# Query and key rows copied inside SBUF from permuted projections, and the second x loaded at the opening

## The edit

The query and key columns of the weight are loaded to a buffer of their own (the space of `x_res`) and ScalarE writes them to `w_qkv` with the columns of each tile permuted, so that a projection comes out in the order of partitions (row, head). The parts are then copied within SBUF to `q_rows` and `k_rows`, twelve copies of 128 KB per tile, in the order in which the parts are made; the DRAM tensor `qk_parts`, its stores and its reads are gone. The raw `w_q2` is loaded to the space of `x1`. In the opening the load of the second x is issued ahead of the copies, and ScalarE fills the ones of `k_rows` after the split instead of first. In each iteration the store of x2 goes ahead of the context keys' copies.

```diff
@@ -35,7 +35,7 @@
 SHIFT_ROWS = SPLIT_ROWS + 2
 
 
-STACKS = ((2, 0, 3), (0, 1, 2), (5, 2, 1))
+PAIRED = ((0, 0), (0, 1), (0, 2), (1, 0), (1, 1), (2, 0))
 EPS = 1e-5
 QK_SCALE = HD ** -0.5
 GROUP = 4
@@ -66,6 +66,11 @@
 def group_heads(g):
 
     return range(GROUP * g, GROUP * g + GROUP)
+
+
+def rows_of(part, side):
+
+    return [row for row, pair in enumerate(PAIRED) if pair[side] == part]
 
 
 def wait_apart(eng, passed, sem, value):
@@ -162,7 +167,6 @@
 
         x_in = sb("x_in", [P, TILES, D])
         x_res = sb("x_res", [P, TILES, D])
-        w_raw = x_res
         stats = sb("stats", [P, TILES, 6])
         moments = sb("moments", [P, TILES, 2])
         veps = sb("veps", [P, TILES])
@@ -198,6 +202,8 @@
         oT2 = sb("oT2", [P, KD, S])
         xT2 = oT2
         x1 = sb("x1", [P, TILES, D])
+        w_qk_raw = x_res[:, :, :].rearrange("p c d -> p (c d)").rearrange("p (k n) -> p k n", k=KD)
+        w_q2_raw = x1
         ctx_in = sb("ctx_in", [2 * CTX, D])
         mask_in = sb("mask_in", [P, TILES, CTX], I32)
         mask_add = sb("mask_add", [P, TILES, 2, CTX], BF16)
@@ -244,8 +250,8 @@
         part_mid = signal("part_mid", 4)
         part_lo = signal("part_lo", 4)
 
-        qk_stored = [signal(f"qk_stored_{tile}", 16 * 6) for tile in range(KD)]
-        rows_loaded = [signal(f"rows_loaded_{tile}", 16 * 2 * len(STACKS)) for tile in range(KD)]
+        w_qk_set = signal("w_qk_set", 0)
+        rows_loaded = [signal(f"rows_loaded_{tile}", 16 * 2 * PARTS) for tile in range(KD)]
         v_ready = signal("v_ready", 2)
         vprefix_loaded = signal("vprefix_loaded", 16 * GROUP)
         max_full = signal("max_full", SCORE_MAX, MAX_AHEAD)
@@ -388,15 +394,16 @@
                 load_x(0)
 
                 sp.dma_start(identf[:, :], t["c_identity"]).then_inc(first_loaded.sem, 16)
-                for k in range(KD):
-                    sp.dma_start(w_qkv[:, k, :], t["w_qkvT"][k * P:(k + 1) * P, :]).then_inc(first_loaded.sem, 16)
+                sp.dma_start(w_qk_raw, t["w_qkvT"][:, 0:2 * D].rearrange("(k p) n -> p k n", p=P)).then_inc(first_loaded.sem, 16)
+                sp.dma_start(w_qkv[:, :, 2 * D:3 * D], t["w_qkvT"][:, 2 * D:3 * D].rearrange("(k p) n -> p k n", p=P)
+                             ).then_inc(first_loaded.sem, 16)
...
-                for dst, src in ((w_out, "w_outT"), (w_raw, "w_q2T"), (w_k2, "w_k2T"), (w_v2, "w_v2T"), (w_o2, "w_o2T")):
+                for dst, src in ((w_out, "w_outT"), (w_q2_raw, "w_q2T"), (w_k2, "w_k2T"), (w_v2, "w_v2T"), (w_o2, "w_o2T")):
                     const(dst[:, 0:KD, :], t[src].rearrange("(k p) n -> p k n", p=P))
...
-                def stack_rows(dst, src, repeat, loaded):
-
-                    dst = dst.rearrange("p h s -> p (h s)")
-                    for block_, part, count in STACKS:
-                        if repeat:
-                            run = src[part].rearrange("r h s -> r (h s)").unsqueeze(1).broadcast_to([HD, count, dst.shape[-1]])
-                        else:
-                            run = src[0:count].rearrange("x r h s -> r x (h s)")
-                        sp.dma_start(dst[block_ * HD:(block_ + count) * HD, :], run).then_inc(loaded.sem, 16)
-
-                def store_front(n, tile):
-
-                    heads = slice(8 * tile, 8 * tile + 8)
-                    for part, sig in enumerate((part_hi, part_mid, part_lo)):
-                        for side in range(2):
-                            sp.wait_ge(sig.sem, sig.next(n, 2 * tile + side + 1))
-                            store_part(t["qk_parts"][side, part, :, heads, :], parts[:, part, 2 * tile + side, :],
-                                       qk_stored[tile])
-
                 def stack_front(n, tile):
 
                     heads = slice(8 * tile, 8 * tile + 8)
                     if not (isinstance(n, int) and n == -1):
 
                         wait_apart(sp, sp_passed, exp_full.sem, exp_full.count(n, exp_window(n, GROUPS // KD * (tile + 1) - 1) + 9))
-                    sp.wait_ge(qk_stored[tile].sem, qk_stored[tile].next(n, 16 * 6))
-                    stack_rows(q_rows[:, heads, :], t["qk_parts"][0, :, :, heads, :], True, rows_loaded[tile])
-                    stack_rows(k_rows[:, heads, :], t["qk_parts"][1, :, :, heads, :], False, rows_loaded[tile])
-
-                def stack_context_queries(n, tile, parts_):
+                    for part, sig in enumerate((part_hi, part_mid, part_lo)):
+                        for side, rows in enumerate((q_rows, k_rows)):
+                            sp.wait_ge(sig.sem, sig.next(n, 2 * tile + side + 1))
+                            for row in rows_of(part, side):
+                                sp.dma_start(rows[row:SPLIT_ROWS:PARTS, heads, :],
+                                             parts[:, part, 2 * tile + side, :]).then_inc(rows_loaded[tile].sem, 16)
+
+                def stack_context_queries(n, tile):
 
                     heads = slice(8 * tile, 8 * tile + 8)
-                    for block_, part, count in STACKS:
-                        if part in parts_:
-                            sig = (q2_hi, q2_mid, q2_lo)[part]
-                            sp.wait_ge(sig.sem, sig.count(n, tile + 1))
-                            for row in range(block_, block_ + count):
-                                sp.dma_start(q2_rows[row:SPLIT_ROWS:PARTS, heads, :],
-                                             q2_parts[:, part, tile, :]).then_inc(q2_loaded[tile].sem, 16)
+                    for part, sig in enumerate((q2_hi, q2_mid, q2_lo)):
+                        sp.wait_ge(sig.sem, sig.count(n, tile + 1))
+                        for row in rows_of(part, 0):
+                            sp.dma_start(q2_rows[row:SPLIT_ROWS:PARTS, heads, :],
+                                         q2_parts[:, part, tile, :]).then_inc(q2_loaded[tile].sem, 16)
 
                 def stack_shift2(n):
                     sp.wait_ge(shiftT2_ready.sem, shiftT2_ready.count(n, 1))
@@ -475,9 +464,9 @@
 
                     wait_apart(sp, sp_passed, exp_full.sem, exp_full.count(n, exp_window(n, BEFORE_CONTEXT)))
                     sp.wait_ge(k2_stored.sem, k2_stored.count(n, 16 * 3 * KD))
-                    for block_, _, count in STACKS:
-                        for part in range(count):
-                            sp.dma_start(k2_rows[block_ + part:SPLIT_ROWS:PARTS, :, :].rearrange("p h s -> p (h s)"),
+                    for part in range(3):
+                        for row in rows_of(part, 1):
+                            sp.dma_start(k2_rows[row:SPLIT_ROWS:PARTS, :, :].rearrange("p h s -> p (h s)"),
                                          t["ctx_k_parts"][part].rearrange("r h s -> r (h s)")).then_inc(k2_loaded.sem, 16)
 
                 def tiles_of(src):
@@ -497,38 +486,32 @@
                     if ahead:
                         sp.wait_ge(ln_done.sem, ln_done.next(n, TILES))
                         load_x(n + 2)
-                    if first:
-                        sp.wait_ge(consts_set.sem, 10)
-                    else:
+                    if not first:
                         sp.wait_ge(x1_ready.sem, x1_ready.count(n, 2))
                     sp.dma_start(x_res[:, :, :], tiles_of(t["x"][n])).then_inc(xres_loaded.sem, 16)
-                    if not last:
-                        store_front(n, 0)
                     if not first:
                         for tile in range(KD):
-                            stack_context_queries(n, tile, range(3))
+                            stack_context_queries(n, tile)
                     if not last:
                         stack_front(n, 0)
                     stack_shift(n, 1)
                     if not first:
                         stack_shift2(n)
-                    if not last:
-                        store_front(n, 1)
                     if not first:
                         sp.wait_ge(mask_ready.sem, mask_ready.count(n, 1))
                     sp.dma_start(mask_in[:, :, :], tiles_of(t["mask"][n])).then_inc(mask_loaded.sem, 16)
                     if not last:
                         stack_shift(n, 0)
                         stack_front(n, 1)
-                    split_context_keys(n)
                     if not first:
                         store_x2(n)
-
-                for tile in range(KD):
-                    store_front(-1, tile)
-                    stack_front(-1, tile)
+                    split_context_keys(n)
+
                 sp.wait_ge(ln_done.sem, TILES)
                 load_x(1)
+                sp.wait_ge(w_qk_set.sem, KD)
+                for tile in range(KD):
+                    stack_front(-1, tile)
                 stack_shift(-1, 0)
                 iteration(0)
                 for dst, src in later_loads:
@@ -538,7 +521,7 @@
                 iteration(B - 2, ahead=False)
                 iteration(B - 1, last=True, ahead=False)
                 for tile in range(KD):
```

(25 more changed lines are left out.)

## The computation

```python
x = x + _L0_attn_ref(_layernorm(x, axis=-1), L0_attn_w_qkv, L0_attn_w_out)
x = x + _L0_xattn_ref(_layernorm(x, axis=-1), ctx_1024, ctx_1024, mask_BxSxS2_if1, ...)
x = x + _L0_ffn_ref(_layernorm(x, axis=-1), ...)

# in _L0_attn_ref
qkv = x @ w_qkv.T
q, k, v = jnp.split(qkv, 3, axis=-1)
q, k, v = (heads(q), heads(k), heads(v))
o = _windowed_global_attention(q, k, v)
o = o.transpose(0, 2, 1, 3).reshape(Bb, S_, Dm)
return o @ w_out.T
```

## The kernel as it stood

| | before |
|---|---|
| median of 3 runs | 1358.25 us (1356.44 to 1360.38) |
| the profiled execution: time | 1355.92 us |
| the profiled execution: span | 1354.0 us |
| PE busy | 1146.4 us (85%) |
| DVE / ACT / POOL busy | 755.0 / 514.4 / 465.2 us |
| busy PE from 22.0 to 34.0 us, of 12.0 us | 0.00 us, granted clock 0.68 |
| from 34.0 to 51.5 us, of 17.5 us | 1.87 us, granted clock 0.50 |
| from 51.5 to 65.0 us, of 13.5 us | 9.05 us (DVE 11.56 us), granted clock 0.50 |
| from 406 to 474 us, of 68 us | 62.50 us, granted clock 1.00 |
| load of x_in, 512 KB, issue to landing | 3.8 us |
| first store of a part in the opening, issue | 17.19 us |
| layernorm of the first x complete | 10.4 us |
| ScalarE's first copy of transposed features `xT` (128x512) in the opening | at 11.59 us, 0.60 us |
| one tile's six reads from `qk_parts` in an iteration, late heads | issued from 377.35 to 381.04 us; the first late scores run at 394.25 us |
| read of `q_rows` and `k_rows` from `qk_parts`, issue to landing | 3.8 to 6.9 us, median 5.5 us |

### One profiled run, no edit

The page is one execution under the profiler, slowest core; times in us unless marked ns, Lnnn a source line. Parts: engine busy times, 40 slices in busy tenths (PEclk is TensorE's granted clock), DMA queues, the critical chain, the costliest instruction groups (busy, mean ns, idle before and its releaser), DMA issues. The chain is left out here.

```text
span 1354.0 us, 27319 instructions
## 1 busy us (share of the span) xinstructions
PE 1146.4 (85%) x8590; PEld 785.2 (58%) x8591; DVE 755.0 (56%) x2171; ACT 514.4 (38%) x1089; POOL 465.2 (34%) x679
## 2 busy tenths in 40 slices
PE   3498989899999998999785569999884799999997
PEld 1144546455464554645443235666663699999996
DVE  2445555775766668565633226566665356566564
ACT  4043534445444444444341134444440323323321
POOL 2033423425144252433321011344433244444444
PEclk8588989999999999999886779999997799999999
DMA  6342543534245261443201025444445311111110
GB/s 179 84 106 54 146 119 80 146 76 136 67 117 133 56 169 29 123 113 76 69 23 51 28 90 180 125 124 151 134 139 179 102 47 53 52 50 57 53 51 8
DMA packets 103921, 127.83 MB, mean 94 GB/s; under 512 B 29052, under 2 KB 86911, under 8 KB 100672
## 3 DMA queue, kind: packets, MB, share of 16 engines
q1 hardware_dynamic: 98784, 113.24, 30.6%
q0 software_dynamic: 4512, 12.92, 2.5%
q10 hardware_dynamic: 576, 1.06, 0.2%
HBM read 78.83 MB, written 35.89 MB: 85 GB/s over the span
## 5 line engine op out<-in xcount | busy, mean ns | idle before, releaser
L885 ACT ACTIVATE probs<-ps_b 128x512 f32<-128x512 f32 (+2 forms) x352 | 175.2, 537 | 129.3 <-PE ps_b L1270 67.8
L567 POOL TENSOR_SCALAR_AFFINE_SELECT probs<-probs 128x512 f32<-128x512 f32 x128 | 81.3, 635 | 312.8 <-ACT probs L885 308.5
L2510 PE MATMUL ps_c<-keep_w,e_hT 128*128 x624 | 141.0, 379 | 0.0
L2510 PEld LDWEIGHTS ps_c<-keep_w,e_hT 128*128 128x128 f32 x624 | 115.7, 190 | 14.1
L677 DVE CUSTOM_DVE_ANT_0 ps_a<-ps_a,mask_qk 128x256 f32<-128x256 f32 x256 | 102.1, 453 | 28.7 <-PE ps_a L1095 28.5
L1095 PE MATMUL ps_a<-k_rows,q_rows 96*128 96x256 bf16 (+1 forms) x512 | 89.9, 275 | 8.7 <-DVE top L677 7.5
L2466 ACT ACTIVATE e_w_now<-keep_w 128x1024 f32 x78 | 78.2, 1050 | 32.7 <-PEq L1712 20.6
L671 DVE TENSOR_REDUCE top<-ps_a 128x2 f32<-128x512 f32 (+1 forms) x96 | 64.6, 684 | 35.7 <-PE ps_a L1095 35.6
L1126 PE MATMUL ps_b<-q_rows,k_rows 98*128 98x256 bf16 (+1 forms) x512 | 79.6, 271 | 0.3 <-ACT probs L885 0.3
L2470 ACT ACTIVATE e_yT<-ps_d 128x256 f32<-128x256 f32 x39 | 14.9, 383 | 169.6 <-PE ps_d L2489 169.6
L1169 PE MATMUL ps_c<-probs,v_ones 128*32 128x256 f32 (+1 forms) x1024 | 70.7, 380 | 7.2 <-POOL probs L570 6.7
(11 more groups left out here) (222 smaller groups left out, 2329.0 us busy)
## 6 DMA issues: line engine op xcount, KB each, us to landing
qk_parts<-parts SPq DMA_DIRECT2D x96, 128.0 KB
q_rows<-q_parts SPq DMA_DIRECT2D x96, 128.0 KB, 2.4
e_row<-sorted_rows SPq DMA_DIRECT2D x39, 258.0 KB, 2.7
keep_w<-in_e_w SPq DMA_DIRECT2D x16, 512.0 KB, 4.4
keep_w<-in_e_w SPq DMA_DIRECT2D x8, 1024.0 KB, 9.1
q_rows<-qk_parts SPq DMA_DIRECT2D x16, 384.0 KB, 4.1
k_rows<-qk_parts SPq DMA_DIRECT2D x16, 384.0 KB, 5.8
x_in<-in_x SPq DMA_DIRECT2D x8, 512.0 KB, 3.8
```

The costliest lines, as they stand in the source:

```text
L567: nc.gpsimd.affine_select(own, own, [[0, TILES], [1, P]], ALU.is_ge, keep_zero, base=0, channel_multiplier=-1).then_inc(probs_cut.sem, 1)
L885: nc.scalar.activation(probs[:, user % 2, lo:lo + width], ps_exp[:, f % 2, 0:width], ACT.Exp).then_inc(exp_done.sem, 1)
L2510: mm = nc.tensor.matmul(ps_out[:, s, 0:D], hT[:, s, f, :], w2[:, bass.ds(e * KF * D + f * D, D)], start=(f == 0), stop=(f == KF - 1))
```

## On the chip

| | before | after |
|---|---|---|
| median | 1358.87 us (1356.44 to 1360.38, 4 runs) | 1328.3 us (1327.28 to 1328.7, 4 runs) |
| profiled execution: time, span | 1355.92, 1354.0 us | 1328.08, 1326.1 us |
| first maxima of VectorE | 51.23 us | 29.07 us |
| shift of the opening, start of its last step | 64.52 us | 41.91 us |

A forecast was written before the change was run, and what follows sets the result against it. The prediction took the attention loop to be bound by TensorE, with the change acting mainly on the opening, where TensorE stands idle. Its sum was 1358.25 - 22.7 (opening) - 4 (loop) = 1331.5 us, range 1320 to 1345.

The forecast's parts named there:

- a start of the maxima at 28.5 us: Opening: with both waits removed, VectorE starts the maxima near 28.5 us in place of 51.2.
- a shift complete near 42: Opening: VectorE's stretch up to the shift stays 13.5 us long, so the shift is complete 22.7 us earlier.
- The weight permutations: Opening: two on ScalarE, some 0.6 to 1.2 us each, fit ahead of the transposed features at 11.6.
- The term of 4 us for the loop: Iterations: 4 us off for copies replacing the round trip, TensorE's one 3.2 us wait and earlier context queries' copies.
- That the context queries' copies would start earlier: Loop: with the stores gone these copies start earlier as well; counted within the 4 us, no size of its own.
- Late rows: Loop: late heads' copies issue slower but land faster, so they are there near 387 us as before, used at 394.
- The strongest way to a slower time: Loop: SyncE's queue limits each iteration, delaying prefix copies and loads some 7 us in six iterations: 1377 us; slower 0.04.
- the 3 us left for it in the range: TensorE's clock: full clock may come back sooner, worth up to 3 us, left in the range.
- the shorter idle stretch: Opening: less idle time of TensorE may bring the full clock back sooner, worth up to 3 us.

## Review

### Why the prediction was right, and where a term was not

**The result.** The change took the median from 1358.87 to 1328.3 us, ratio 0.9776 (0.9759 to 0.9793). The forecast was 1331.5 us, 1320 to 1345.

**The main cause: VectorE starts the first maxima 22.2 us sooner.** In the kernel before VectorE stood still in the opening, the part ahead of iteration 0, until the second x had landed, since its statistics stand ahead of the maxima in its program, and the load was issued only at 41.9 us behind the stores and reads of the rows. The forecast was a start of the maxima at 28.5 us and a shift complete near 42; they were 29.07 and 42.1 us, 22.6 us sooner than before. With only the load of x moved ahead, in the kernel before, the shift came 14.5 us sooner and the kernel took 1343.14 us against 1357.99. With only that load put back behind the copies, in the changed kernel, the shift came 12.2 us sooner than before and it took 1344.88 us. With the loop's half of the change and the opening's way through DRAM it took 1355.54 us, and on the same chip the whole change took 1333.29 us: the opening is 22.3 of the 27.7 us gained there. The 22.2 us of the maxima add up from two waits, one behind the other. The load of x ended last; moved ahead alone, it gave 14.2 us, and then the rows' way through DRAM held the maxima for the other 8.0. With the copies alone the load was still the last wait, but it stood behind less work in SyncE's queue and was issued at 33.28 us instead of 41.92, which gave 12.2 us.

That the shift fell right to 0.1 us is in part luck: the maxima began 0.6 us later than forecast, and their stretch took 13.0 us instead of 13.5.

**The weight permutations cost nothing.** The forecast put ScalarE's two permuted writes of the weight at 0.6 to 1.2 us each, ahead of ScalarE's first copy of the features. They took 2.05 us together from 8.02 us, and that copy started at 11.54 us, as before at 11.59.

**The term of 4 us for the loop was about 1 us too high, and one of its reasons was wrong.** The forecast took 4 us for the copies that replace the round trip in the iterations. The five full iterations from iteration 2 took 405.5 us after and 406.6 before: 1.1 us. The single wait for early rows, ahead of them, fell from 3.2 to 1.4 us: 1.8 us. That makes 2.9 us. The split of the five iterations holds over all traces: 405.4 to 405.5 us in the four with copies, 406.4 to 406.6 us in three with the round trip and 408.9 in a fourth. The wait is less steady: 1.4 to 3.2 us in the four with copies and 3.2 to 4.8 in the others. That the context queries' copies would start earlier with the stores gone was wrong: they were issued at 409.8 us before and at 380.0 after, 29.8 us apart, which is just the lead that the kernel had there, since they wait for the parts that ScalarE makes. Late rows came at the time forecast: the last copy was issued by 355.3 us, which with the 29.8 us and a landing of 2.4 is 387.5 on the clock of the kernel before, against 387. The strongest way to a slower time that the forecast named, a loop limited by SyncE's queue, did not come true: the period was 81.4 us in both.

**The clock gave more than the 3 us left for it in the range, and stood at nothing in the sum.** From the shift to iteration 2 the changed kernel took 167.2 us at a granted clock of 0.94, before 174.4 us at 0.89, for the same work. Of the 7.2 us, 5.4 are TensorE's busy time, so the clock, and 1.8 the wait for rows. Most of the clock's part lies 20 to 35 us behind the shift, where before 108 matmuls ran at 0.66 and after 146 at 1.00. The reason in the forecast was the shorter idle stretch, and the runs speak against it. With 120 matmuls in that idle stretch the kernel before took 1358.43 us against 1357.99, and the stretch behind the shift 176.0 us at 0.90; the clock of 0.99 that the matmuls held was gone before the shift, at 0.50 in the stretch of the maxima. And the changed kernel with the second x late, whose TensorE resumed some 12 us sooner than before, took 174.3 us at 0.89. Over eight traces the length goes mostly with the clock, and less with the way of the rows:

| rows in the loop | granted clock | wait for rows | shift to iteration 2 |
|---|---|---|---|
| copied: the change; the change again; only the loop of the change; the change with x late | 0.94; 0.92; 0.92; 0.89 | 1.4; 2.5; 3.2; 2.7 us | 167.2; 170.4; 170.8; 174.3 us |
| through DRAM: only the opening of the change; before with x early; before; before with filler matmuls | 0.95; 0.94; 0.89; 0.90 | 3.9; 3.4; 3.2; 4.8 us | 168.7; 170.3; 174.4; 176.0 us |

A second trace of the changed kernel had 170.4 us, so 4.0 of the 7.2 us came again. Each kernel but the changed one has a single trace, and executions of one kernel differ by up to 16 us, so that this table can't tell a kernel's own clock from that of one execution. Why one kernel meets fewer low stretches there than another stays open: no run steered it. The Trainium skill ("TensorE: Matmul & The Clock Gate", Part 1, What's actually happening) says that the default is the throttled clock, that activity releases it, and that the point of release varies from run to run; the granted clocks of 0.50 in the idle opening and 1.00 in the dense loop, and the scatter of 0.92 to 0.94 for one kernel agree. Its account of idle gaps that bring the clock down (the same page, HAM oscillation) agrees with the fall to 0.50 from 34 us on; filling the gap did not bring the time back here.

**The sum.** 26.7 us were forecast and 30.6 measured by the medians. Up to the last store of x2 the traces give 31.1: the opening 22.6 for 22.7, the loop about 3 for 4, the clock 5.4 for nothing. The two errors partly cancel. Behind that store the traces lose 3.2 us in work that the change doesn't touch, so that their spans differ by 27.9 us only.

### What to carry to other kernels

Read which instruction an engine's program places first in an idle stretch: a load that nobody needs soon, but whose consumer stands ahead of the critical work, can be a longer wait than the work's own data. Where two waits hold the same instruction, ask for each what becomes the last wait once it is gone: here each repair alone gave 13 to 15 us and both gave 28 to 31. A round trip through DRAM that a bound engine hides was worth little here however many bytes it moves: with 38 MB less traffic in the whole kernel, five iterations took 1.1 us less, and one wait 1.8 us less.

### What the runs showed of the hardware

A copy of 128 KB inside SBUF landed 2.4 us after its issue (median of 192). Reads of 128 to 384 KB from DRAM took 3.8 to 6.9 us. The Trainium skill ("DMA: Bandwidth & Descriptors", Anatomy of one DMA — SWDGE (gpsimd) path) puts the fixed part of a transfer at about 2 us, most of it the receipt from the memory written; the 2.4 us agree, though these transfers were issued by SyncE and not by GpSimd.

The order in which a store's partitions lie in DRAM seems to count: with six stores of 128 KB whose partitions went to DRAM in their own order the dependent reads of the opening's second tile started 3.9 us behind the last issue (one trace), with permuted partitions 5.8 to 6.0 us (three traces). No run changed the order alone, so this cause is argued and not shown.

TensorE kept its clock of 2.4 GHz (granted 0.99 from 22 to 52 us) while a filler kept it busy to 48 us. After an idle time of 3.73 us behind it the clock was at 1.2 GHz (granted 0.50 from 52 to 65.6 us), while TensorE worked in bursts behind VectorE, 8.92 us busy of 13.6: the same 128x512 matmul took 0.38 us at 48.5 us and 0.61 us at 52.8 us. The filler ahead of that stretch gained nothing.
